# Weight dequantisation and the query chain moved into other stages of a decoder kernel

### What does this kernel compute?

```python
def apply_rope(x, sin, cos):
    return x * cos[None, None] + rotate_half(x) * sin[None, None]
...
def lpbq_dequant(w):
    O, I = w.shape
    qmax = 2.0 ** (W_BITS - 1) - 1.0
    wb = w.reshape(O, I // BLOCK, BLOCK)
    s = jnp.maximum(jnp.max(jnp.abs(wb), axis=-1, keepdims=True) / qmax, 1e-12)
    wq = jnp.clip(jnp.round(wb / s), -qmax - 1.0, qmax) * s
    return wq.reshape(O, I)
...
def _L0_attn_ref(x, W_qkv, b_qkv, W_out, b_out):
    qkv = (jnp.einsum('bsd,de->bse', x, W_qkv) + b_qkv).reshape(B, S, NUM_HEADS, 3 * D_K)
    q, k, v = (qkv[..., :D_K], qkv[..., D_K:2 * D_K], qkv[..., 2 * D_K:])
    scores = jnp.einsum('bshd,bsgd->bshg', q, k) / np.sqrt(D_K)
    attn = jax.nn.softmax(scores, axis=-1)
    context = jnp.einsum('bshg,bsgd->bshd', attn, v).reshape(B, S, NUM_HEADS * D_K)
    return jnp.einsum('bsd,de->bse', context, W_out) + b_out

def _L0_xattn_ref(q, k, v, attn_mask, key_padding_mask, Wq, Wk, Wv, Wo):
    qh = (q @ Wq.T).reshape(B, Tq, H, hd).transpose(0, 2, 1, 3)
    kh = (k @ Wk.T).reshape(B, Tk, H, hd).transpose(0, 2, 1, 3)
    vh = (v @ Wv.T).reshape(B, Tk, H, hd).transpose(0, 2, 1, 3)
    qh = apply_rope(qh, sin_q, cos_q)
    kh = apply_rope(kh, sin_k, cos_k)
    scores = jnp.einsum('bhqd,bhkd->bhqk', qh, kh) / np.sqrt(hd)
    scores = scores + attn_mask
    scores = jnp.where(key_padding_mask[:, None, None, :], NEG_INF, scores)
    attn = jax.nn.softmax(scores, axis=-1)
    out = jnp.einsum('bhqk,bhkd->bhqd', attn, vh)
    return out.transpose(0, 2, 1, 3).reshape(B, Tq, H * hd) @ Wo.T
...
x = _layernorm(x + _L0_attn_ref(x, ...))
x = _layernorm(x + _L0_xattn_ref(x, ctx_1024, ctx_1024, mask, key_padding, ...))
x = _layernorm(x + _L0_ffn_ref(x, w_gate, w_up, w_down))
```

### What was edited?

The dequantisation becomes a generator whose pieces VectorE runs between the row maxima of the heads, from row tile 48 on, with rounding and clipping on GpSimd. All three weights are transposed behind the heads, two directly behind them and the third where it was. The layer norm, transposes and projection of the first batch's queries move into steps 5 and 6 of the mixing, their rotation and split to its end; the second batch's run during the first heads. The masks are spread over VectorE and GpSimd anew, and ScalarE issues their load. Buffers move to fit, and several semaphores are merged without a change in order.

```diff
 (TensorE)
             for i in range(NT):
...
                 context_v(i)
+                if i == 5:
+                    pe.wait_ge(sg("v0_copied"), 2 * i + 2)
+                    ln_transposes(0, 0, QT, 4)
+                if i == 6:
+                    pe.wait_ge(loaded["qk0"], 32)
+                    pe.wait_ge(sg("v0_copied"), 2 * i + 2)
+                    of_norm(pe, "xT_copied", 0, QT)
+                    project_q0(0, 4)
+                    project_q0(1, 4)
...
-            pe.wait_ge(sg("qkv_copied"), NT)
-            weights_transposed(0, ((0, FC, KC),))
...
-            for n in range(4):
-                m_, c_ = n % KC, n // KC
-                if m_ == 0:
-                    ln_transposes(0, QT * c_, QT * c_ + QT)
...
-            weights_transposed(3, ((1, FC, KC),))
...
                 for n in range(2):
                     score(n, 0)
                     score(n, 1)
+                ln_transposes(0, QT, NT, 6)
+                of_norm(pe, "xT_copied", 0, NT)
+                project_q0(2, 6)
+                project_q0(3, 6)
...
             attend_full()
+            pe.wait_ge(sg("dequantised"), 6)
+            weights_transposed(0, ((0, FC, KC), (1, FC, KC)))
 (ScalarE)
                 k0_part0(i)
+                if i == 5:
+                    xT_out(0, 0, QT, 4)
+                if i == 6:
+                    q0_in(0, 4)
+                    q0_in(1, 4)
+                if i == 7:
+                    act.wait_ge(sg("k0_ready"), 8)
+                    load(maskraw, t["attn_mask"].rearrange("(t p) n -> p t n", p=P), "masks")
 (VectorE)
             def dequantise(w):
+                n = "102".index(str(w))
                 wn = wnat(w).rearrange("p r n -> p (r n)").rearrange("p (g n) -> p g n", n=QB)
+                halves = [(wn[:, g:g + 24], slice(g, g + 24)) for g in (0, 24)]
+                for a, g in halves:
+                    yield link(dve.tensor_reduce(bsc[:, w, 0, g], a, AX, ALU.max, apply_absolute_value=True))
                 link(TS(bsc[:, w, 0, :], bsc[:, w, 0, :], 1.0 / 7.0, 1e-12, ALU.mult, ALU.max))
+                yield link(dve.reciprocal(bsc[:, w, 1, :], bsc[:, w, 0, :]))
+                for a, g in halves:
+                    yield TT(a, a, col(bsc[:, w, 1, g], QB), ALU.mult).then_inc(sg("w_scaled"), 1)
+                for k in range(5):
+                    yield
+                for k, (a, g) in enumerate(halves):
+                    dve.wait_ge(sg("w_clipped"), 2 * n + k + 1)
+                    yield TT(a, a, col(bsc[:, w, 0, g], QB), ALU.mult).then_inc(sg("dequantised"), 1)
...
                 link(product_a(dve, qkvs[i % 2], 0, HV))
+                if i == 5:
+                    ln_rows(0, 0)
                 dve.wait_ge(sg("prod1_pool"), i + 1)
...
-            dve.wait_ge(loaded["ffn"], 16 * 4)
-            dequantise(0)
+            q0_rope(0)
+            q0_rope(1)
             normed_mix(NT - 1)
+            q0_rest(0)
+            dve.wait_ge(loaded["masks"], 16)
+            dve.wait_ge(sg("padv"), 1)
+            for step in mask_tile(dve, link, 0, 0):
+                pass
+            q0_part2(0)
+            q0_rest(1)
             residual(NT - 1, 0, ps[6][:, 0:D], sg("y0"), NT, "0")
             ln_step(0, NT - 1)
-            dequantise(1)
...
+            q0_part2(1)
...
+                q_steps = {5: (q0_rope, 2), 7: (q0_rest, 2), 9: (q0_part2, 2), 10: (q0_rope, 3), 12: (q0_rest, 3), 14: (q0_part2, 3)}
+                weights = itertools.chain(dequantise(1), dequantise(0), dequantise(2))
                 for n in range(FT):
                     row_max(n)
+                    if n in q_steps:
+                        q_steps[n][0](q_steps[n][1])
...
+                    if n >= 48 and n % 2 == 0:
+                        next(weights, None)
...
                 link(amax(f, ffn_u[:, f, :]))
-                if f == 1:
-                    dequantise(2)
 (GpSimd)
             for n in range(8):
+                if n == 5:
+                    rstd_group(0, 0)
                 mix_b(n)
                 if n >= 1:
                     k0_part2(n - 1)
                 mix_fold(n)
                 if n < 7:
                     mix_a(n + 1)
+                else:
+                    q0_sine(0)
+                    q0_sine(1)
+                    pool.wait_ge(sg("aT_ready"), QT)
+                    pad_values(pool, link, 0)
+                    pool.nop().then_inc(sg("padv"), 1)
                 k0_rope(n)
                 k0_rest(n)
+            rstd_group(0, 1)
             k0_part2(7)
+            pool.wait_ge(loaded["masks"], 16)
+            pool.wait_ge(sg("prod2_ready"), NT)
+            for q in (1, 3):
+                for step in mask_tile(pool, link, 0, q):
+                    pass
+                pool.nop().then_inc(sg("mask"), 1)
...
                 for n in range(FT):
                     shift(n, S2, "f")
...
+                    if n in rounding:
+                        rounding[n][0](*rounding[n][1:])
```

More of the change, by code:

```diff
@@ L4 @@
+import itertools
 from contextlib import ExitStack
@@ L80, in build, with chunk_in @@
         attTf = attT[:].rearrange("p a b c -> p (a b c)")
-        def chunk_in(n, base):
-            return work[n % 2] if base < 12 else (work[0], work[1], attTf)[n % 3]
+        def chunk_in(n):
+            return (work[0], work[1], attTf)[n % 3]
         otT = work[0]
@@ L99, in build @@
         v0 = R2[:, 0:4096].rearrange("p (t n) -> p t n", t=NC)
-        maskn = [[R2[:, 4096 + 1024 * q:5120 + 1024 * q] for q in range(QT)],
+        maskn = [[R2[:, 7168 - 1024 * q:8192 - 1024 * q] for q in range(QT)],
                  [xT[:, 0, :], xT[:, 1, :], cs[:, 0, :], cs[:, 1, :]]]
@@ L116, in build @@
         ssc, esc = spare[:, 1536:1792], spare[:, 1792:2048]
-        raw_k = [[a[:, b + 512 * i:b + 512 + 512 * i] for i in range(2)] for a, b in ((spare, 2048), (R4, 1536))]
-        raw_q = [[R1[:, 1024 * k + 512 * i:512 + 1024 * k + 512 * i] for i in range(2)] for k in range(4)]
+        osumf = osum[:].rearrange("p t h d -> p (t h d)")
+        raw_k = [[a[:, b + 512 * i:b + 512 + 512 * i] for i in range(2)] for a, b in ((spare, 2048), (osumf, 0))]
+        raw_q = [[a[:, b + 512 * i:b + 512 + 512 * i] for i in range(2)]
+                 for a, b in ((R4, 4096), (R4, 5120), (R3, 2048), (R3, 3072))]
+        roped_q = [R4[:, 6656:7168], R4[:, 7168:7680], work[1], work[3]]
         BR = 96
@@ L128, in build @@
         vs1 = R4[:, 0:2048].rearrange("p (t n) -> p t n", t=NT)
-        padv = [R1[:, 7168:8192], wq0[:].rearrange("p c s n -> p (c s n)")]
+        padv = [att[:].rearrange("p a b -> p (a b)")[:, 1024 * b:1024 * b + 1024] for b in range(2)]
         R3u, R3w = R3[:, 0:1024], R3[:, 1024:3072]
@@ L270, in build, with pad_values @@
         rstd = sb("rstd", [P, NT])
[L272 to L280, removed]
+        def pad_values(eng, link, b):
+            link(eng.tensor_scalar(padv[b], keyok[:, b * S2:b * S2 + S2], -PAD_SCORE, PAD_SCORE, ALU.mult, ALU.add))
         def mask_tile(eng, link, b, q):
             ok = keyok[:, b * S2:b * S2 + S2]
[L285 to L292, removed]
+            yield link(eng.tensor_tensor(maskn[b][q], maskraw[:, q, :], ok, ALU.mult))
+            yield link(eng.tensor_tensor(maskn[b][q], padv[b], maskn[b][q], ALU.subtract))
         def turned_att_pair(act, copy, i, key):
@@ L397, in _, with q0_store @@
                 store(kpart(n), part_stored[n % 2], k0_parts, PART_K, m, c)
-            sp.wait_ge(sg("v0_copied"), NC)
-            load(maskraw, t["attn_mask"].rearrange("(t p) n -> p t n", p=P), "masks")
+            def q0_store(n):
+                sp.wait_ge(sg("q_last"), n + 1)
+                store(qpart(n, 0), batch_stored[n // KC], q0_parts, PART_Q, n % KC, n // KC)
+            q0_store(0)
+            q0_store(1)
+            for k in range(2):
+                sp.wait_ge(part_stored[k], 48 * 4)
+            sp.wait_ge(batch_stored[0], 48 * 2)
+            full_head(sp, 0)
+            full_head(sp, 1)
             sp.wait_ge(sg("y0"), NT)
+            swap(2, "q0", raw_q[2], "q0_swapped0")
+            swap(3, "q0", raw_q[3], "q0_swapped1")
             load(wqkv1[:], kcv(t["L1_Wqkv"]), "l1")
             load(wproj1[:], kcv(t["L1_Wproj"]), "l1")
-            for n in range(4):
[L405 to L416, removed]
-            for h in range(2, NH):
+            for h in range(2, NH):
+                if h == 5:
+                    q0_store(2)
+                    q0_store(3)
+                    sp.wait_ge(sg("q0_roped"), 4)
+                    load(wnat(0), t["w_up"].rearrange("(r p) n -> p r n", p=P), "raw_w")
+                    load(wnat(2), t["w_down"].rearrange("(r p) n -> p r n", p=P), "raw_w")
                 if h == H:
@@ L509, in context_v @@
                     wait(pe, sg("v0_copied"), tile - 1)
+                    if i == 6 and s == 0:
+                        of_norm(pe, "xT_copied", 0, QT)
+                    if i == 7:
```

(170 more changed lines are left out.)

132 lines of the change are left out of this document (64 added, 68 removed).

### What did one profiled run look like?

How to read it: one execution, slowest core, us unless ns; L and a number is a source line. 1 busy time by engine, 2 the same in 40 slices (tenths; PEclk the granted TensorE clock), 3 DMA queues, 4 the chain that set the end, 5 groups by cost and what they waited for, 6 DMA issues and landing times.

```text
span 978.4 us, 12980 instructions
## 1 busy us (share of the span) xinstructions
PE 788.1 (81%) x4558; PEld 514.6 (53%) x4558; DVE 645.3 (66%) x1200; ACT 384.9 (39%) x767; POOL 423.7 (43%) x427
## 2 busy tenths in 40 slices
PE   5688876654999999999977941397998979996997
PEld 2455654422566666666643320274666654774476
DVE  3888788897887667666656778855666651344624
ACT  0021112123566666666632356215555523223340
POOL 2799999772666665656500000011776710000000
PEclk9798999785999999999997985599999989999999
DMA  8311211424111111111030001417221100002001
GB/s 298 123 44 55 75 44 43 136 111 160 41 39 38 37 38 38 38 37 42 22 86 1 0 0 55 161 44 257 92 64 58 50 22 1 1 1 86 1 1 44
DMA packets 48168, 60.71 MB, mean 62 GB/s; under 512 B 3494, under 2 KB 40582, under 8 KB 47592
## 3 DMA queue, kind: packets, MB, share of 16 engines
q1 hardware_dynamic: 46532, 58.31, 17.9%
q10 hardware_dynamic: 1572, 1.57, 0.5%
HBM read 39.94 MB, written 16.78 MB: 58 GB/s over the span
## 4 chain that ended last, share of the span: by engine, by line
PE 56%; DVE 15%; POOL 13%; issue 6%; ACT 4%; DMA 3%; SPq 2%; POOLq 0%; DVEq 0%; ACTq 0%
PE psum L475 37%; PE psum L652 12%; POOL R L217 4%; PE psum L702 3%; DVE small L1454 2%; POOL qks L1671 2%; POOL R L225 2%; PE psum L669 1%; SPq L352 1%; DMA R<-in_key_pad 1%; ACT work L946 1%; PE psum L723 1%; ACT R L1076 1%; POOL R L1698 1%; POOL R L1679 1%
## 5 line engine op out<-in xcount | busy, mean ns | idle before, releaser
L1735 POOL TENSOR_SCALAR R<-R,negm 128x1024 f32<-128x1024 f32 (+4 forms) x256 | 218.5, 857 | 130.4 <-DVE negm L1391 109.0
L1055 ACT ACTIVATE R<-psum 128x512 f32<-128x512 f32 x256 | 139.2, 595 | 63.4 <-PE psum L652 63.4
L475 PE MATMUL psum<-R 128*128 128x128 f32 (+4 forms) x768 | 143.9, 344 | 1.7 <-ACT R L946 0.9
L1719 POOL TENSOR_TENSOR rstd<-small 128x4 f32<-128x4 f32 x12 | 13.9, 1157 | 292.4 <-DVE small L1262 292.4
L652 PEld LDWEIGHTS psum<-ident_s,R 128*128 128x128 f32 x1024 | 115.7, 142 | 41.6 <-issue 22.4
L652 PE MATMUL psum<-ident_s,R 128*128 128x128 f32 x1024 | 136.5, 277 | 1.1 <-POOL R L1735 0.8
L475 PE MATMUL psum<-qks 96*128 96x512 bf16 (+3 forms) x384 | 117.1, 363 | 6.7 <-DMA qks<-k_parts 3.7
L475 PEld LDWEIGHTS psum<-R 128*128 128x128 f32 (+1 forms) x768 | 96.4, 159 | 38.4 <-issue 20.1
L946 ACT ACTIVATE R<-psum 128x512 f32<-128x512 f32 (+3 forms) x99 | 49.2, 510 | 133.7 <-PE psum L475 118.0
L1391 DVE CUSTOM_DVE_ANT_0 R<-psum,R 128x1024 f32<-128x1024 f32 x64 | 77.9, 1222 | 35.0 <-PE psum L475 27.5
L475 PE MATMUL psum<-R,vst 128*32 128x512 f32 (+3 forms) x768 | 82.5, 547 | 1.0 <-ACT R L1076 0.7
(11 more groups left out here) (242 smaller groups left out, 1244.9 us busy)
## 6 DMA issues: line engine op xcount, KB each, us to landing
qks<-q_parts SPq DMA_DIRECT2D x64, 96.0 KB
qks<-k_parts SPq DMA_DIRECT2D x32, 192.0 KB
R<-in_ctxT SPq DMA_DIRECT2D x2, 2048.0 KB, 7.9
R<-in_W SPq DMA_DIRECT2D x2, 2048.0 KB, 10.9
R<-R SPq DMA_DIRECT2D x24, 128.0 KB, 2.0
k_parts<-qks SPq DMA_DIRECT2D x8, 384.0 KB, 2.5
q_parts<-R SPq DMA_DIRECT2D x8, 384.0 KB, 2.9
qks<-k_parts SPq DMA_DIRECT2D x32, 96.0 KB
```

What stands on the lines that cost most here:

```text
L475: return pe.matmul(o, l, r, start=a, stop=z, skip_group_check=True)
L1055: act.activation(pT[h % 2][:, 4 * half:4 * half + 4, q * P:q * P + P], ps[4 + half][:].rearrange("p (k q) -> p k q", k=4), ACT.Exp)\
L1735: TS(tneg[n % 4][:, 0:w], tneg[n % 4][:, 0:w], -1.0, negm[:, n % 4:n % 4 + 1], ALU.mult, ALU.add)\
```

### How long did it take before?

| what | value |
| --- | --- |
| time, median of three runs | 979.68 us |
| profiled execution, its own time | 980.18 us |
| its span | 978.4 us |
| mean granted TensorE clock, share of full speed | 0.919 |
| TensorE busy | 788.1 us (81%) |
| VectorE busy | 645.3 us (66%) |
| GpSimd busy | 423.7 us (43%) |
| ScalarE busy | 384.9 us (39%) |
| 120 to 160 us (mixing): TensorE, VectorE, GpSimd busy of 40 | 29.68, 32.31, 37.93 us |
| 215 to 225 us (ahead of the heads): TensorE, VectorE, GpSimd busy of 10 | 0.00, 9.77, 7.12 us |
| 300 to 400 us (heads): TensorE, VectorE, GpSimd busy of 100 | 100.00, 68.58, 60.01 us |

### What was predicted before the run?

It took a chain of waits to bound the time before the heads and TensorE within them. A 20 us gain, cancelled by 20 us lost in the mixing, left the first score near 235; heads +8 gave 988 us, between 979 and 995.

### Faster or slower?

Run time went up by 2.0%.

The changed kernel took 1000.57 us, the median of four runs (997.68 to 1002.77), beside 980.05 us for the kernel before (979.25 to 983.03). It is slower, by some 2%: the ratio is 1.0202, with a 95% interval of 1.0167 to 1.0237.

A forecast was written before the change was run, and what follows sets the result against it.

The forecast's parts named there:

- The two waits in the mixing: Mixing, steps 5 and 6: VectorE waiting for GpSimd's root loses 9.6 us, the mixing sum behind ScalarE's copies some 9 us.
- What stays between the last fold and the first score: From the last product (177.1) to the first score: remaining chain of sines, rotation, masks, split, stores and loads, up to 38 us.
- the 5 us for the split, the residual, the root and the last parts of the queries: Between last product and first score: one item of the 38 us sum, put at 5 us.
- The load of the masks: Between last product and first score: one item of the 38 us sum, put at 10 us.
- The first head: In the heads: TensorE gains the query transposes and projection, 5 us together (projection 3.70), of which 1 comes back.
- Dequantising among the heads: In the heads: dequantising between row maxima costs perhaps 2 us.
- The weight transposes behind the heads: Behind the last head: the weight transposes cost 2 us.
- a way to a faster kernel: Mixing: copies come in time, first score at 226, end at 978 us; chance of any faster kernel 0.14.
- the second wait: Mixing: TensorE's transposes wait for ScalarE's copies behind its key part, so the mixing sum ends some 9 us late.

### Why was the prediction right in kind and wrong in size?

The prediction was a slower kernel, 988 us, between 979 and 995. It was slower, but by 20.5 us instead of 8: 1000.57 us. The main cause is the one forecast: two instructions placed into the mixing made the engines wait for each other. VectorE normalises in step 5 ahead of its reduction, with a root that GpSimd computes only later, and ScalarE copies the turned rows behind a key part that waits for GpSimd's rotation. With both orders mended the kernel took 981.65 us instead of 1000.57, level with the 980.95 of the kernel before. That the mended kernel is level and not faster has a second cause: its first score comes 14.6 us earlier, and slower heads take that back. Those heads are where the prediction was most too cheap: 8 us, and they cost 16.6.

- **The two waits in the mixing.** The prediction had 9.6 and some 9 us, and 20 us for the mixing together with two more copies. GpSimd's products in step 5 and step 6 waited 7.83 and 9.91 us, and what follows its last fold started at 195.11 instead of 177.10 us, although the steps had begun 0.94 us sooner: 19.0 us lost. Mending the first order alone took 9.1 us off, the second alone 11.7, both 18.9. This step was right.
- **What stays between the last fold and the first score.** The prediction added up 38 us and so had the first score near 235. It took 42.6 us, and the score came at 237.69. The term that failed is the 5 us for the split, the residual, the root and the last parts of the queries: it did not name the normalising of the last four tiles, which stands among them in VectorE's order, and this stretch took 12.6 us (215.62 to 228.20). Four normalisings took 6.10 us there, where they take 1.4 beside an idle GpSimd, and a last part 2.49 instead of 0.69. With GpSimd's masks held back they took 2.21 and 0.69. The load of the masks, put at 10 us, took 7.6 from its issue to the first multiplication, and so gave part of it back.
- **The first head.** The prediction put the second batch's transposes and projection there at 5 us, of which 1 would come back. From the first score to the first values it took 8.06 us longer. This step failed in two ways. The price of 3.70 us for the projection was read from a stretch at the upper clock level (granted 1.00, which is 2.4 GHz); here TensorE had been idle for 27.05 us, the transposes ran at a granted clock of 0.50, the lower level of 1.2 GHz, and the projection at a mean of 0.66 took 5.47 us. And behind it, in VectorE's order, came a mask tile of 2.48 us that waits for the third row's score. With the projection ahead of the first score the kernel took 993.30 us and the first head 16.8 us.
- **The next four heads.** The prediction had nothing for them; they took 3.04 us longer. In this stretch the second batch's rotation and split run between VectorE's row maxima, and TensorE waits 0.74 us for a head's data, whose load is issued behind two weight loads and six stores, the last three of which wait for VectorE's last split. No run took these apart, and the cause stays open.
- **Dequantising among the heads.** The prediction had perhaps 2 us, and it measured 5.53; without the arithmetic the stretch is back at the time before the change. One price for both engines' pieces was too low: 2.5 us of it fell in heads with GpSimd's rounding or clipping, where a rounding of 768 elements took 2.78 us and the shift of 1024 elements, which it delays, 1.12; 3.0 us fell in heads with VectorE's pieces alone. No run left out one engine's pieces only, so that this division is rough.
- **The weight transposes behind the heads.** The prediction had 2 us. From the last values to the end nothing changed (486.28 and 486.27 us).

In sum the heads and their end cost 16.6 us instead of 8, and the first score came 2.7 us later instead of at the same time: those two sizes are the miss. The prediction also named a way to a faster kernel: without the second wait the first score would come at 226 and the end at 978. With ScalarE's copies put first the score did come at 226.77, but the time was 988.85 us, because the heads cost as much there. No run put the earlier projection and both mended orders together.

### What carries over to other kernels?

Work moved into a stage with idle engines must also find its place in each engine's order: ask of every moved instruction what it waits for, what stands behind it on its engine, and whether the engine that it waits for is itself waiting on something behind it. An idle stretch ahead of a wait for data is the free place, and a few lines later the same work costs its full time: here 7 us hung on whether a projection stood ahead of or behind four matmuls. Price an instruction from a row with the same neighbours, at the same clock, and on the engine that will run it.

### What did the runs show of the hardware?

- VectorE and GpSimd slowed each other far beyond their own times: in the changed kernel one normalising of 128x256 took 0.41 us in the median and up to 2.50 us beside GpSimd's masks. Four of them took 1.38 us beside an idle GpSimd, 6.10 beside its masks and, with the first batch's normalising moved behind VectorE's second product, 7.33 beside its products; GpSimd's product of 2.48 us took 4.59 there. The Trainium skill (SBUF — State Buffer, section "SBUF: two separate sides") says that the two share a pair of SBUF ports as an exclusive lock, which VectorE's instructions need in a two-port mode or with two inputs in SBUF, and that one instruction keeps to its end while the other engine is blocked. The traces agree in the lengths: single normalisings grew by up to 2.1 us beside GpSimd instructions of 2.17 to 2.67 us. Which mode VectorE ran in no run shows.
- On GpSimd the same form of instruction differs by its operations: adding and then subtracting a constant took 2.78 us for 128x768, minimum and maximum with constants 0.83 us for the same tile, and the shift 1.12 us for 128x1024.
- The clock fell with the waits: from 120 to 160 us the mean granted clock was 0.71 where it had been 1.00, and the sum of step 5, behind 12.97 us of idle time among the transposes, took 7.76 us instead of 6.71.
